# Attention with scores computed three pairs ahead, maxima turned two pairs ahead, and one context burst for each pair

## The diff under test

- `AHEAD` goes from 2 to 3: the scores of three pairs are computed ahead of the loop, and then those of pair u+3 beside pair u.
- The maxima of pair u+2 (`TURN`) rather than u+1 are turned at the third group of pair u, copied and sent to the stack.
- The two bursts become one, of all 36 blocks (72 instructions), after the ninth group.
- The stacks have 6 buffers rather than 4; those of v stay at 4 (`VBUFS`). `qkv_stage` loads constant rows into all six.
- The loop in steps of eight pairs, which offset the semaphores' values, is written out plainly. It was unrolled before as well.

```diff
--- before.py
+++ after.py
@@ -751,7 +751,8 @@
 
 KPARTS = 5
 QPARTS = 3
-BUFS = 4
+BUFS = 6
+VBUFS = 4
 MAX_ROW = P - 3
 
 
@@ -866,8 +867,8 @@
                     rest, stored, n_stored, alibi_q=None):
     rows = QROWS + (ALIBI if alibi_q is not None else 0)
     PAIRS = BATCH * HEADS
-    AHEAD = 2
-    STEP = 8
+    AHEAD = 3
+    TURN = 2
     NG = len(GROUPS)
     LAG = 2
     VW = QT * (HD + 1)
@@ -879,7 +880,7 @@
         masked_row = s.sb("masked_row", [P, ROWS, SEQ], BF16)
         negm, m_rest = s.sb("negm", [P, 2, QT]), s.sb("m_rest", [P, QT])
         parts, rows_m = s.sb("parts", [P, 2, P], BF16), s.sb("rows_m", [3 * QT, 2, P], BF16)
-        prob, vh, ctx = s.sb("prob", [P, SLOTS, CH]), s.sb("vh", [P, BUFS, VW]), s.sb("ctx", [P, 2, CTX_COLS])
+        prob, vh, ctx = s.sb("prob", [P, SLOTS, CH]), s.sb("vh", [P, VBUFS, VW]), s.sb("ctx", [P, 2, CTX_COLS])
         stack_in = [s.sem(f"stack_in{i}") for i in range(BUFS)]
         row_in = [s.sem(f"row_in{i}") for i in range(BUFS)]
         ctx_stored = [s.sem(f"ctx_stored{i}") for i in range(2)]
@@ -894,81 +895,67 @@
         turned_max = out[:, CTX_COLS:CTX_COLS + P // 2].bitcast(BF16)
         block = s.block()
 
...
             sp.wait_ge(stored, n_stored)
             for u in range(BUFS):
-                load(0, u)
-            max_rows(0, 0)
-            body(0, 0, STEP, first=True)
-            for it in range(1, PAIRS // STEP):
-                body(it * STEP, it, STEP if it + 1 < PAIRS // STEP else 0)
+                load(u)
+            for u in range(TURN):
+                max_rows(u)
+            for u in range(PAIRS):
+                if u + TURN < PAIRS:
+                    max_rows(u + TURN)
+                for n, x in enumerate(late):
+                    if u == 2 * n + 3:
+                        sp.wait_ge(late_split, n + 1)
+                        x.store(sp, 1, late_stored)
+                if u + BUFS == HEADS and late:
+                    sp.wait_ge(late_stored, n_late)
+                if u + BUFS < PAIRS:
+                    sp.wait_ge(scoreT_done, (u + 1) * NG)
+                    load(u + BUFS)
+                store(u)
             for i in range(2):
...
             def take_v(u):
-                if u >= BUFS:
-                    pool.wait_ge(pv_done, BURSTS * (u - BUFS + 1) + 4)
-                nc.gpsimd.tensor_copy(vh[:, u % BUFS, :], v_tok[:, u // HEADS, u % HEADS, :, :]).then_inc(v_taken, 1)
+                if u >= VBUFS:
+                    pool.wait_ge(pv_done, BURSTS * (u - VBUFS + 1))
+                nc.gpsimd.tensor_copy(vh[:, u % VBUFS, :], v_tok[:, u // HEADS, u % HEADS, :, :]).then_inc(v_taken, 1)
 
...
-            split_max(0)
-            split_max(1)
+            for u in range(AHEAD):
+                split_max(u)
...
 
-            def turn_max(base, u):
-
-                pe.wait_ge(parts_done, base + u + 1)
+            def turn_max(u):
+
+                pe.wait_ge(parts_done, u + 1)
+                if u >= TURN:
+                    pe.wait_ge(ctx_done, u - TURN)
                 if u:
-                    pe.wait_ge(ctx_done, base + u)
+                    pe.wait_ge(rows_done, u)
                 nc.tensor.transpose(turned_max, parts[:, u % 2, :], ident_b).then_inc(turned, 1)
 
-            def scoresT(base, it, u, g):
+            def scoresT(u, g):
                 n = u * NG + g
                 if g == 0:
-                    pe.wait_ge(row_in[u % BUFS], it * (STEP // BUFS * 16) + (u // BUFS + 1) * 16)
-                pe.wait_ge(exp_done, base * NG + n + 1)
+                    pe.wait_ge(row_in[u % BUFS], (u // BUFS + 1) * 16)
+                if n >= 2:
+                    pe.wait_ge(exp_done, n - 1)
                 t = 0
                 for kt, q0, q1 in GROUPS[g]:
                     last = nc.tensor.matmul(st[:, n % 2, t * P:(t + q1 - q0) * P], ks[u % BUFS][:, kt * P:(kt + 1) * P],
@@ -1048,107 +1038,98 @@
                     t += q1 - q0
                 last.then_inc(scoreT_done, 1)
 
-            def pv(base, u, k, more):
-                pe.wait_ge(exp_done, base * NG + u * NG + FIRST[k + 1] + 2)
+            def pv(u, k):
+                pe.wait_ge(exp_done, u * NG + FIRST[k + 1])
                 if k == 0:
-                    pe.wait_ge(masked, base * 2 + u * 2 + 2)
-                    pe.wait_ge(v_taken, base + u + 1)
-                    pe.wait_ge(rows_done, base + min(u + 2, STEP + more))
-                    pe.wait_ge(ctx_done, base + u + 1)
+                    pe.wait_ge(masked, u * 2 + 2)
+                    pe.wait_ge(v_taken, u + 1)
+                    pe.wait_ge(rows_done, min(u + TURN + 1, PAIRS))
+                    if u:
+                        pe.wait_ge(ctx_done, u)
                 for kt, qt in BURST[k]:
                     tile, half = min(qt, QT - 1 - qt), qt // (QT // 2)
                     g, t = PLACE[kt, qt]
                     last = nc.tensor.matmul(out[32 * tile:32 * tile + HD + 1, half * P:(half + 1) * P],
-                                            vh[:, u % BUFS, kt * (HD + 1):(kt + 1) * (HD + 1)],
+                                            vh[:, u % VBUFS, kt * (HD + 1):(kt + 1) * (HD + 1)],
                                             prob[:, (u * NG + g) % SLOTS, t * P:(t + 1) * P],
                                             start=k == 0 and kt == qt < QT // 2, stop=(kt, qt) in BURST[k][-4:],
                                             tile_position=(0, 32 * tile), skip_group_check=True)
                 last.then_inc(pv_done, 1)
 
-            def before():
-                for u in range(AHEAD):
-                    for g in range(QT):
-                        if u and g == 2:
-                            turn_max(0, u - 1)
-                        scores(0, 0, u, g)
-                for n in range(LAG):
-                    scoresT(0, 0, 0, n)
-
-            def body(base, it, more):
-                for n in range(STEP * NG):
-                    u, g = divmod(n, NG)
-                    if g == 2 and u + 1 < STEP + more:
-                        turn_max(base, u + 1)
-                    if u + AHEAD < STEP + more and g < QT:
-                        scores(base, it, u + AHEAD, g)
-                    if n + LAG < (STEP + more) * NG:
-                        scoresT(base, it, *divmod(n + LAG, NG))
-                    if g + 1 in BURST_AT:
-                        pv(base, u, BURST_AT.index(g + 1), more)
-
-            steps(pe, before, body)
+            for u in range(AHEAD):
+                for g in range(QT):
+                    if g == 2 and 0 < u <= TURN:
+                        turn_max(u - 1)
+                    scores(u, g)
+            for n in range(LAG):
+                scoresT(0, n)
+            for n in range(PAIRS * NG):
+                u, g = divmod(n, NG)
+                if g == 2 and u + TURN < PAIRS:
+                    turn_max(u + TURN)
+                if u + AHEAD < PAIRS and g < QT:
+                    scores(u + AHEAD, g)
+                if n + LAG < PAIRS * NG:
+                    scoresT(*divmod(n + LAG, NG))
+                if g + 1 in BURST_AT:
+                    pv(u, BURST_AT.index(g + 1))
 
...
-            def take_rows(base, u):
-                dve.wait_ge(turned, base + u + 1)
+            def take_rows(u):
+                dve.wait_ge(turned, u + 1)
                 nc.vector.tensor_copy(rows_m[:, u % 2, :], turned_max[0:3 * QT, :]).then_inc(rows_done, 1)
 
             dve.wait_ge(cleared, 2)
             for u in range(PAIRS + AHEAD):
                 for g in range(QT):
                     if u < PAIRS:
-                        row_max(0, u, g)
-                    if g == 2 and 0 < u <= PAIRS:
-                        take_rows(0, u - 1)
+                        row_max(u, g)
+                    if g == 2:
+                        if 0 < u <= TURN:
+                            take_rows(u - 1)
+                        if u >= AHEAD and u - AHEAD + TURN < PAIRS:
+                            take_rows(u - AHEAD + TURN)
...
-FIRST = (0, 4, len(GROUPS))
-BURST_AT = (5, 9)
-BURSTS = 2
+FIRST = (0, len(GROUPS))
+BURST_AT = (9,)
+BURSTS = 1
 SLOTS = 12
 PLACE = {blk: (g, t) for g, runs in enumerate(GROUPS)
          for t, blk in enumerate((kt, qt) for kt, q0, q1 in runs for qt in range(q0, q1))}
 
-BURST = [[(kt, qt) for g in range(2) for kt, qt, _ in GROUPS[g]] + [(kt, qt) for kt in (0, 1) for qt in range(4, 8)],
-         [(kt, qt) for kt in (2, 3) for qt in range(4, 8)] +
+BURST = [[(kt, qt) for g in range(2) for kt, qt, _ in GROUPS[g]] + [(kt, qt) for kt in range(4) for qt in range(4, 8)] +
          [(0, 1), (0, 2), (0, 3), (4, 7), (4, 6), (1, 2), (1, 3), (5, 7), (5, 6), (4, 5), (2, 3), (6, 7)]]
 CTX_COLS = 2 * P
 
...
```

More of the change, by code:

```diff
@@ L895, in attention_stage, with load @@
         block = s.block()
-        def steps(eng, before, body, after=lambda: None):
-            before()
-            for it in range(PAIRS // STEP):
```

(72 more changed lines are left out.)

## The computation

```python
def _alibi_attention(x, W_qkv, W_o):            # layer 2; 2 x 1024 positions, 16 heads of 8
    q, k, v = split_heads(x @ W_qkv.T)
    scores = jnp.einsum('bhqd,bhkd->bhqk', q, k) * scale
    scores = scores - slopes * rel
    scores = jnp.where(pos[None, :] > pos[:, None], jnp.finfo(scores.dtype).min, scores)
    weights = jax.nn.softmax(scores, axis=-1)
    return jnp.einsum('bhqk,bhkd->bhqd', weights, v).transpose(0, 2, 1, 3).reshape(b, s, d) @ W_o.T

def _L3_attn_ref(...):                          # layer 3: the same attention twice, without the slopes
    ctx = _causal_attn(q, k, v)
    conv_out = conv_general_dilated(ctx_c, conv_w, padding=[(1, 1)]) + conv_b[None, :, None]
    ctx2 = _causal_attn(q2, k, v)               # q2: conv_out in heads
    return ctx2.reshape(b, s, d) @ out_w.T + out_b
```

## The kernel as it stood

| what | value |
|---|---|
| time, median of 3 | 2124.52 us (2120.76 to 2124.75) |
| the profiled execution | 2129.67 us, its span 2127.9 us |
| TensorE, VectorE, ScalarE, GpSimd busy | 1796.1, 1222.3, 860.9, 330.2 us |
| granted TensorE clock, mean; in 1610 to 1820 us | 0.909; 1.00 |
| from 1610 to 1820 us (210 us): TensorE, VectorE, ScalarE busy | 197.5, 158.0, 151.8 us |
| copies of the context (one a pair), first to last, three stages | 939.8 to 1165.8; 1595.2 to 1817.7; 1878.7 to 2099.8 us |
| usual distance of two such copies; of the last two | 7.15 us; 6.65, 6.25 us |
| first scores of the first stage, first scoresT | 918.3, 930.5 us |
| first load of the stacks, first and second stage | 911.3, 1567.0 us |
| last product of the second `qkv_stage` on TensorE begins | 1565.3 us |

### Profiler output for the unedited kernel

The page is one execution under the profiler, slowest core; times in us unless marked ns, Lnnn a source line. Parts: engine busy times, 40 slices in busy tenths (PEclk is TensorE's granted clock), DMA queues, the critical chain, the costliest instruction groups (busy, mean ns, idle before and its releaser), DMA issues. The chain is left out here.

```text
span 2127.9 us, 33710 instructions
## 1 busy us (share of the span) xinstructions
PE 1796.1 (84%) x12659; PEld 906.2 (43%) x12659; DVE 1222.3 (57%) x2376; ACT 860.9 (40%) x1466; POOL 330.2 (16%) x770
## 2 busy tenths in 40 slices
PE   6799999966877887769998687999379999599996
PEld 3344444422333334435554433444245555255554
DVE  3433333347998995467885411112747887288883
ACT  2122222245222212336776132333127777167773
POOL 0011111110000000033222011121014223033231
PEclk8799999977998997779999689999669999799998
DMA  5250000000000000113111353000023111121111
GB/s 180 39 119 1 0 0 0 1 0 0 0 0 0 0 0 0 50 55 98 64 61 48 107 110 41 0 0 0 9 73 102 62 62 54 55 68 65 61 64 56
DMA packets 85109, 91.09 MB, mean 43 GB/s; under 512 B 10410, under 2 KB 64044, under 8 KB 84052
## 3 DMA queue, kind: packets, MB, share of 16 engines
q1 hardware_dynamic: 84948, 88.94, 14.6%
HBM read 64.61 MB, written 23.72 MB: 42 GB/s over the span
## 5 line engine op out<-in xcount | busy, mean ns | idle before, releaser
L1103 ACT ACTIVATE att_prob<-att_scoresT 128x512 f32<-128x512 f32 x864 | 474.5, 596 | 228.1 <-PE att_scoresT L1046 214.0
L1137 DVE CUSTOM_DVE_ANT_0 att_masked_row<-att_wide,mask 128x640 bf16<-128x640 f32 (+3 forms) x384 | 392.7, 1023 | 90.8 <-PE att_wide L1029 90.2
L1046 PE MATMUL att_scoresT<-a_qs,a_ks 128*128 128x128 bf16 (+3 forms) x1824 | 330.5, 270 | 19.1 <-DMA a_qs<-att_rows_m 11.8
L392 PE MATMUL moe_down<-moe_hid,m_moe_down 128*128 128x512 f32 x512 | 261.8, 598 | 0.0
L1061 PE MATMUL att_out<-att_prob,att_vh 128*9 128x128 f32 x6912 | 225.4, 274 | 2.9 <-ACT att_prob L1103 2.9
L1137 DVE CUSTOM_DVE_ANT_0 att_masked_row<-att_narrow,mask 128x128 bf16<-128x128 f32 (+3 forms) x384 | 187.2, 487 | 66.7 <-PE att_narrow L1029 66.7
L445 DVE TENSOR_TENSOR moe_hid<-moe_relu,moe_up 128x512 f32<-128x512 f32 x128 | 87.9, 687 | 224.4 <-ACT moe_relu L413 224.4
L1029 PE MATMUL att_wide<-a_ks,a_qs 125*128 125x512 bf16 (+3 forms) x768 | 208.8, 354 | 0.0
L1046 PEld LDWEIGHTS att_scoresT<-a_qs,a_ks 128*128 128x128 bf16 x1824 | 135.8, 98 | 155.1 <-ACT att_prob L1103 47.8
L1061 PEld LDWEIGHTS att_out<-att_prob,att_vh 128*9 128x9 f32 x6912 | 169.9, 90 | 33.6 <-issue 20.3
L458 POOL TENSOR_TENSOR x<-x,moe_wout 128x512 f32<-128x512 f32 x64 | 83.9, 1311 | 644.8 <-DVE moe_wout L427 373.1
(11 more groups left out here) (279 smaller groups left out, 1968.3 us busy)
## 6 DMA issues: line engine op xcount, KB each, us to landing
moe_comb<-comb SPq DMA_DIRECT2D x16, 1024.0 KB, 25.0
a_qs<-q_parts SPq DMA_DIRECT2D x96, 144.0 KB
a_ks<-k_parts SPq DMA_DIRECT2D x96, 144.0 KB
ctx<-att_ctx SPq DMA_DIRECT2D x96, 128.0 KB, 4.2
k_parts<-a_k_parts SPq DMA_DIRECT2D x20, 256.0 KB, 3.7
q_parts<-a_q_parts SPq DMA_DIRECT2D x18, 256.0 KB, 3.2
m_moe_up<-in_moe_up SPq DMA_DIRECT2D x2, 2048.0 KB, 10.0
m_moe_down<-in_moe_down SPq DMA_DIRECT2D x2, 2048.0 KB, 14.5
```

The costliest lines, as they stand in the source:

```text
L392: ins = nc.tensor.matmul(down[:, e % 2, :], w_down[:, k * P:(k + 1) * P], hid[:, k % (2 + LAG), :], start=c == 0, stop=c == FC - 1)
L1046: last = nc.tensor.matmul(st[:, n % 2, t * P:(t + q1 - q0) * P], ks[u % BUFS][:, kt * P:(kt + 1) * P], qs[u % BUFS][:, q0 * P:q1 * P], sta ...
L1103: nc.scalar.activation(prob[:, n % SLOTS, :], st[:, n % 2, :], ACT.Exp).then_inc(exp_done, 1)
L1137: nc.vector.tensor_tensor_reduce(masked_row[:, n % ROWS, 0:(qt + 1) * P], ps[:, 0:(qt + 1) * P], mask[:, SEQ - (qt + 1) * P:SEQ], -1.0, FL ...
```

## Measured

New time over old: 1.0198, so slower.

The changed kernel takes 2166.38 us (median of 4 runs, 2162.11 to 2167.28) against 2124.36 us: a ratio of 1.0198, 95% interval 1.018 to 1.0215. It is slower by 42 us; 7 us had been forecast. The profiled spans are 2165.6 and 2127.9 us.

What follows compares the result with a forecast made beforehand. The prediction took TensorE's order of work to bound the attention loops. Its terms, -14 us in the loops, +14 for the third pair of scores and +7 for constant rows, gave +7 us: 2131 us, range 2108 to 2149 us.

Steps and rivals of the forecast that it cites:

- Constant rows ahead of the stores of q and k: Ahead of the loops: four more transfers, 2.1 us each, one of two stages waits, the other hides most: +7 us.
- The third pair of scores: Ahead of each loop: 5.2 us or more of added scores, less a shorter first row wait: +14 us.
- The loops: Three attention loops: pair at 7.1 us, last three at 6.75, against 7.2 on average: about 14 us saved.
- The wait of 0.56 us for the row transfer: TensorE's wait in each pair of the loops, 0.56 us, removed by turning the maxima a pair earlier.
- VectorE's part: In the loops: narrow buffer free 3.45 us after the burst, 0.25 us later than ScalarE needs; pair put at 7.1 us.
- the strongest way to the other side: Loops: narrow buffer does not delay ScalarE, disturbed pairs hidden; pair 6.85 us, kernel near 2111 us; chance of faster 0.33.

## Afterwards

### Why the prediction was wrong

**The main cause of the 42 us is the six buffers of the q and k stacks, through the transfers that they put ahead of the loops.** With the six buffers alone (two bursts and the old depth, in the new loop) the kernel takes 2165.07 us, 1.0206 times the kernel before; the full change is at 1.0198. With four buffers in the same loop and the single burst it takes 2133.75 us, 1.0057 times. In the traces of the kernels before and after, 18.3 us lie between the first constant rows of the stacks and the first scores of two stages (33.3 and 35.6 us became 43.4 and 43.9). Another 24.1 us lie between the first scores and the first transposed scores (`scoresT`) of three stages (12 us became 20).

**The direction was right, the sum was not: +7 us forecast, +42 measured.** The prediction added three terms.

- *Constant rows ahead of the stores of q and k, +7 us forecast, 18.3 us measured.* The mechanism was right. The size was off because I let one of the two stages hide most of the delay and took 2.1 us for each added transfer. Neither stage hid it (+10.0 and +8.3 us), which is 2.3 us for each of the eight added transfers. Putting these rows behind the stores brought only 3 us a stage back: the first stack load was then issued in time, but 13.6 us rather than 7.1 passed from there to the first scores.
- *The third pair of scores, +14 us forecast, 24.1 us measured, by another mechanism.* This is the step that failed. I took 5.2 us or more of scores a stage, less a shorter wait for the first row transfer, and counted nothing for the stack loads of the two added buffers, which are issued ahead of that row. The wait for the row grew instead. The row was ready 8.4 us after the first scores, its issue came 2.7 us later, behind the sixth buffer's loads, and 9.3 us passed from there to its use. With the six buffers but only two pairs of scores ahead the stretch is 20.3 us as well. With the added loads behind the first rows it is 12.4 us with two pairs ahead and 17.6 us with three. So the third pair does cost 5.2 to 5.5 us a stage, but here it lay hidden under the transfers.
- *The loops, -14 us forecast, -6.5 us measured.* The forecast's own figures (28 pairs at 7.1 us and three at 6.75 in each stage, against 7.2 on average) give -12 rather than -14. The usual pair was forecast at 7.1 us and took 7.18; the last three, without scores, were put at 6.75 each and took 6.73, 6.74 and 6.40. The wait of 0.56 us for the row transfer, which I counted as removed, was not the last to end: with the full depth and two bursts only the first row of each stage is waited for, and the usual pair still takes 7.14 to 7.15 us. What gates the second burst there is ScalarE's last exponential. ScalarE had been idle for 1.10 us just before, waiting for TensorE, which works on the first burst and the wide scores first. What the depth brought is that the stores of the second batch's q and k no longer disturb the pairs beside them (8.8 and 9.8 us in the first stage before, each with a wait of 1.7 to 2.0 us for the row). All pairs of a stage with scores are even to 0.1 us in the changed kernel, 221.0 us from first to last context copy where it was 226.0, 222.5 and 221.1.

**The single burst is a small loss.** Alone, on four buffers and the old depth, it makes the kernel 0.57% slower (2133.75 us, ratio 1.0037 to 1.0077), most of it in the disturbed pairs; with the full depth it makes the three loops 4 us longer (221.0 us each rather than 219.6). What it saves is small: the first of two bursts has idle gaps of 0.21 us ahead and 0.22 us behind on TensorE's weight loads, which fall away, while the last burst keeps its 0.1 us ahead and 0.22 us behind. By the Trainium skill, "TensorEngine Tiling (Array Packing)", section Key Properties, a change of tiling mode drains TensorE; the gaps at the bursts' ends agree with it, but no run here separates a drain from other causes. And during 1.87 us of weight loads ScalarE runs out of filled buffers. It sits idle for 1.46 us ahead of the context copy and 0.28 us elsewhere, where it had idled 1.10, 0.40 to 0.58 and 0.25 us in three places: no gain.

**VectorE's part was judged rightly.** I had put the pair above ScalarE's chain because the narrow score buffer comes free 0.25 us too late for it; ScalarE's gap there is 0.28 us. With the maxima cut to 128 columns the gap is gone, the pair falls from 7.18 to 6.80 us and the kernel to 2125.64 us (one run, which also has the exponential's scale at zero).

**Of the strongest way to the other side** (the pair at 6.85 us, 2111 us in all) one half happened: the disturbed pairs went away. The other did not, since the narrow buffer does hold ScalarE up.

What stays open: why the added constant rows still cost 6.7 and 4.4 us in the two stages when they are issued behind the stores. While they were issued in the changed kernel the core's 16 DMA engines were busy for 0.17 of the time on average, and for 0.19 while the first row was on its way, so most of them stood idle on average; what made each transfer take 2.3 us is not shown, and no kernel was tried in which they travel on another queue. The differences between the full change, the buffers alone and the full depth with two bursts (1.0198, 1.0206, 1.0177) lie within overlapping intervals. That the depth gains 11 us on the buffers alone and the burst costs 4 us in the loops is read from one trace of each. The rewritten loop was never timed with nothing else changed.

### What to carry to other kernels

More buffers are not free where one queue fills them all at the start: list what is issued ahead of the first small transfer that the pipeline waits for, and give a deeper rotation's extra loads a place behind it (this took the kernel with six buffers alone from 1.0206 to 1.0069). Before counting a removed wait as time, follow what ends last at the same spot; here another engine's result arrived as late as the row did. A third stage of run-ahead is worth its prologue only if something in the loop is disturbed often enough: here the smoothing gave 11 us in all, against 5.2 to 5.5 us of work ahead of the loop in each of three stages, once nothing else hid that work.

### What the runs showed of the hardware

- The time to issue a transfer depended on how many stood before it: of the twelve transfers of constant rows in the first stage after (112 or 106 KB each), the first four took 0.25 to 0.35 us each to issue, the later ones 0.26 to 4.39 us. Meanwhile the 16 DMA engines were busy for only 0.17 of the time (51 GB/s), where the stores and their landing right behind (908.7 to 926.8 us) reached 0.42 (139 GB/s).
- The same row transfer takes at most 2.1 us from its issue to its use in the loop (1741.65 to 1743.70, one burst and four buffers) and 9.3 us behind the loads of six buffers (940.32 to 949.59, the buffers alone). The Trainium skill, "DMA: Bandwidth & Descriptors", section "Queues, rings and completion order", says that each DMA engine takes the descriptors in the issuing engine's ring in ring order; the 9.3 us agree with it.
- The weight loads of the context bursts keep one pace whatever the burst's length: 0.77 us for 32 instructions, 0.99 for 40 and 1.87 for 72, which is 0.0275 us for each further one in both steps.
